# LSTM bias folded into the input weights, and end states of the warm-up kept in SBUF

### What is the reference?

```python
# _L0_gnn_ref, h = layernorm(x)
Wh = h @ W
e = leaky_relu(Wh @ a[:256] + (Wh @ a[256:]).T, 0.2)
e = e * mask + NEG * (1.0 - mask)            # mask = adj > 0, 8192 x 8192
x = x + elu(softmax(e, axis=1) @ Wh)
# _L0_ffn_ref, x = layernorm(x)[None]
x_proj = einsum('btd,gd->btg', x, W_ih) + b_ih + b_hh
def step(carry, xp):
    h, c = carry
    i, f, g, o = split(xp + h @ W_hh.T, 4)
    c = sigmoid(f) * c + sigmoid(i) * tanh(g)
    h = sigmoid(o) * tanh(c)
    return (h, c), h
g = argmax(hs @ W_lin.T + b_lin); w = g * hs
inc = cumsum(w); prefix = inc - w; suffix = inc[-1] - inc
out = x + 2.0 * hs + prefix * fw_att + suffix * bw_att
```

### What was edited?

The bias is taken into the input weights. With ones added to each transposed normalised row (in the activation that copies it from PSUM), a product with the weights W' = W + (b - colsum(W)) / 256 gives xn W + b, because the row sums to zero. The column sums are made in the prologue by a product with ones. The end states of the warm-up are copied into a tile in SBUF, and the shifted states are taken up inside the first main tile.

```diff
-        bias = sb("bias", [P, G4], BF16)
+        ends = sb("ends", [P, 2, D])
...
-                            nc.vector.tensor_scalar(t[:, :, lo:hi], t[:, :, lo:hi], scale * f, None, ALU.mult)
+                            nc.vector.tensor_scalar(t[:, :, lo:hi], t[:, :, lo:hi], scale * f, None, ALU.mult).then_inc(wih_scaled, 1)
...
-                follow(v.tensor_copy(pieces, gates[:, :]), 3)
-                v.tensor_scalar(xp[:, :], pieces, ident[:, 0:1], None, ALU.mult)
-                follow(v.tensor_tensor(gates[:, :], gates[:, :], pieces, ALU.subtract), 4)
-                follow(v.tensor_copy(pieces, gates[:, :]), 5)
-                v.scalar_tensor_tensor(out=xp[:, :], in0=pieces, scalar=ident[:, 1:2], in1=xp[:, :], op0=ALU.mult, op1=ALU.add)
-                follow(v.tensor_tensor(gates[:, :], gates[:, :], pieces, ALU.subtract), 6)
-                follow(v.tensor_copy(pieces, gates[:, :]), 7)
-                v.scalar_tensor_tensor(out=bias[:, :], in0=pieces, scalar=ident[:, 2:3], in1=xp[:, :], op0=ALU.mult, op1=ALU.add)
+                dve.wait_ge(row_sum_mm, 1)
+                follow(v.tensor_tensor(gates[:, :], gates[:, :], ps_gg[:, :], ALU.subtract), 3)
+                for k in range(KD):
+                    v.scalar_tensor_tensor(out=wih[:, k, :], in0=gates[:, :], scalar=1.0 / D, in1=wih[:, k, :],
+                                           op0=ALU.mult, op1=ALU.add).then_inc(bias_step, 1)
...
+                pe.wait_ge(wih_scaled, 2)
+                for h in range(2):
+                    for k in range(KD):
+                        last = nc.tensor.matmul(ps_g[h], ones, wih[:, k, h * HALF:(h + 1) * HALF], start=k == 0, stop=k == KD - 1)
+                last.then_inc(row_sum_mm, 1)
...
-                    nc.scalar.copy(xnT[:, :, :].rearrange("p k q -> p (k q)"), ps_x[:, 0:D]).then_inc(xnT_ready, 1)
+                    nc.scalar.activation(xnT[:, :, :].rearrange("p k q -> p (k q)"), ps_x[:, 0:D], ACT.Identity,
+                                         bias=ONE, scale=1.0).then_inc(xnT_ready, 1)
...
+                    if isinstance(n, int) and n == WARM + 1:
+
+                        act.wait_ge(shift_mm, 1)
+                        nc.scalar.copy(hT[:, :, :].rearrange("p k q -> p (k q)"), ps_h[:, 0:D]).then_inc(shifted_h, 1)
...
-                    act.wait_ge(h_ready, WARM)
-                    act.dma_start(end_dram[0], h2[:, :]).then_inc(end_stored, 16)
-                    act.dma_start(end_dram[1], c2[:, :]).then_inc(end_stored, 16)
-                    act.wait_ge(shift_mm, 1)
-                    nc.scalar.copy(hT[:, :, :].rearrange("p k q -> p (k q)"), ps_h[:, 0:D]).then_inc(shifted_h, 1)
+                    pass
...
+                    if isinstance(n, int) and n == WARM + 1:
+
+                        dve.wait_ge(shift_mm, 1)
+                        v.tensor_copy(c2[:, :], ps_x[:, D:2 * D]).then_inc(shifted, 1)
+                        dve.wait_ge(shifted, 1)
                     if prev:
                         new_cell(m)
...
-                    dve.wait_ge(end_stored, 32)
-                    dve.wait_ge(shift_mm, 1)
-                    v.tensor_copy(c2[:, :], ps_x[:, D:2 * D]).then_inc(shifted, 1)
+                    dve.wait_ge(h_ready, WARM)
+                    v.tensor_copy(ends[:, 0, :], h2[:, :])
+                    v.tensor_copy(ends[:, 1, :], c2[:, :])
...
-                    nc.tensor.matmul(ps_g[h], ones_b[:, :], bias[:, h * HALF:(h + 1) * HALF], start=True, stop=False)
                     for k in range(KD):
-                        last = nc.tensor.matmul(ps_g[h], xnT[:, k, :], wih[:, k, h * HALF:(h + 1) * HALF], start=False, stop=k == KD - 1)
+                        last = nc.tensor.matmul(ps_g[h], xnT[:, k, :], wih[:, k, h * HALF:(h + 1) * HALF], start=k == 0, stop=k == KD - 1)
...
+                            if isinstance(n, int) and n == WARM + 1:
+                                pe.wait_ge(shifted_h, 1)
                             h_product(m)
...
-                    pe.wait_ge(shifted, 1)
-                    pe.wait_ge(shifted_h, 1)
...
-                sp.dma_start(x_in[:, 0, :], end_dram[0]).then_inc(end_in, 16)
-                sp.dma_start(x_in[:, 1, :], end_dram[1]).then_inc(end_in, 16)
                 sp.wait_ge(bases_back, 16 * WARM)
-                sp.wait_ge(end_in, 32)
```

More of the change, by code:

```diff
@@ L66, in adj_ffn_kernel @@
     x1_dram = nc.dram_tensor("x1_dram", [P, L, D], F32, kind="Internal").ap()
-    end_dram = nc.dram_tensor("end_dram", [2, P, D], F32, kind="Internal").ap()
     base_dram = nc.dram_tensor("base_dram", [P, L, D], F32, kind="Internal").ap()
@@ L118, in adj_ffn_kernel @@
         spread = sb("spread", [P, SETS, SETS])
-        ones_b = sb("ones_b", [P, P], BF16)
         flag = sb("flag", [P, 2], I32)
@@ L141, in adj_ffn_kernel @@
         TOP = col(56, SETS)
+        ONE = col(53)
         x_all = wh
@@ L162, in adj_ffn_kernel @@
         st_out = w1[:, :].rearrange("p (a b) -> p a b", a=2)
-        pieces = other[:, 3072:3072 + G4 // 2].bitcast(BF16)
         BACK = 4
@@ L187, in adj_ffn_kernel @@
         bias_step, table_step = sem("bias_step"), sem("table_step")
+        wih_scaled, row_sum_mm = sem("wih_scaled"), sem("row_sum_mm")
         wa_ready, part_ready = sem("wa_ready"), sem("part_ready")
@@ L261, in _ @@
                 nc.gpsimd.memset(BIG, 1e30).then_inc(consts, 1)
-                nc.gpsimd.memset(ones_b[:, :], 1.0).then_inc(consts, 1)
+                nc.gpsimd.memset(ONE, 1.0).then_inc(consts, 1)
                 nc.gpsimd.memset(wh[:, :, D:D + 1], 1.0).then_inc(consts, 1)
@@ L380, in _ @@
                 dve.wait_ge(cs_mm, 1)
-                nc.vector.tensor_copy(csum[:, :], ps_g[0][:, 0:D])
+                nc.vector.tensor_copy(csum[:, :], ps_o[0][:, 0:D])
             @block.tensor
@@ L420, in _ @@
                 last.then_inc(stT_mm, 1)
+                pe.wait_ge(wih_scaled, 2)
[3 more added lines that the diff above has]
+                last.then_inc(row_sum_mm, 1)
                 pe.wait_ge(part_ready, L + 1)
-                nc.tensor.matmul(ps_g[0][:, 0:D], ones, part_sum, start=True, stop=True).then_inc(cs_mm, 1)
+                nc.tensor.matmul(ps_o[0][:, 0:D], ones, part_sum, start=True, stop=True).then_inc(cs_mm, 1)
         xi_loaded = [sem("xi_loaded0"), sem("xi_loaded1")]
@@ L443, in adj_ffn_kernel @@
         shift_mm, shifted, shifted_h = sem("shift_mm"), sem("shifted"), sem("shifted_h")
-        shift_made, end_stored = sem("shift_made"), sem("end_stored")
+        shift_made = sem("shift_made")
         x1_free, x1_added = sem("x1_free"), sem("x1_added")
@@ L1019, in adj_ffn_kernel @@
         last_added = sem("last_added")
-        bases_back, end_in, tables = sem("bases_back"), sem("end_in"), sem("tables")
+        bases_back, tables = sem("bases_back"), sem("tables")
         parts = [(0, 2 * D), (2 * D, 3 * D), (3 * D, G4)]
@@ L1207, in _ @@
                 v = nc.vector
-                v.tensor_tensor(x_in[:, 0, :], x_in[:, 0, :], h2[:, :], ALU.subtract)
-                v.tensor_tensor(x_in[:, 1, :], x_in[:, 1, :], c2[:, :], ALU.subtract).then_inc(differ, 1)
+                v.tensor_tensor(ends[:, 0, :], ends[:, 0, :], h2[:, :], ALU.subtract)
+                v.tensor_tensor(ends[:, 1, :], ends[:, 1, :], c2[:, :], ALU.subtract).then_inc(differ, 1)
                 dve.wait_ge(differ, 1)
-                v.tensor_reduce(out=DMX[:, 0:1], in_=x_in[:, :, :], axis=AX.XY, op=ALU.max,
+                v.tensor_reduce(out=DMX[:, 0:1], in_=ends[:, :, :], axis=AX.XY, op=ALU.max,
                                 apply_absolute_value=True).then_inc(differ, 1)
```

### Where does the old version spend its time?

One profiled execution on the slowest core, in us unless ns is written; L12 is line 12 of the kernel. 1 busy time (PEld: TensorE's weight loads), 2 busy tenths in 40 slices (PEclk: granted clock), 3 DMA queues, 4 the chain that ended last, 5 costly groups with the idle time before them and its releaser, 6 DMA issues. The chain is left out here.

```text
span 2835.8 us, 40648 instructions
## 1 busy us (share of the span) xinstructions
PE 2632.5 (93%) x11024; PEld 1995.3 (70%) x11024; DVE 2349.3 (83%) x3395; ACT 2089.0 (74%) x3107; POOL 431.0 (15%) x634
## 2 busy tenths in 40 slices
PE   4669999999999999999899999999999999987993
PEld 3557777777777777777677777777777777764662
DVE  4589999999999999999789999989999999853444
ACT  2488888888888888888788888888888888832331
POOL 3400000000000000000011111111111111223552
PEclk9879999999999999999999999999999999998996
DMA  9135555555555555555555555555555555512334
GB/s 253 33 92 141 141 139 136 135 133 133 134 133 134 133 135 140 141 133 141 136 131 131 130 133 144 135 144 142 135 130 130 130 135 143 137 61 74 117 122 137
DMA packets 107491, 371.10 MB, mean 131 GB/s; under 512 B 24512, under 2 KB 58304, under 8 KB 74560
## 3 DMA queue, kind: packets, MB, share of 16 engines
q1 hardware_dynamic: 91392, 320.35, 47.3%
q0 software_dynamic: 13824, 46.15, 4.2%
q10 hardware_dynamic: 2240, 4.20, 0.5%
HBM read 315.76 MB, written 54.85 MB: 131 GB/s over the span
## 5 line engine op out<-in xcount | busy, mean ns | idle before, releaser
L929 PE MATMUL ps_o<-wh,turnd 128*128 128x257 f32 x8192 | 1849.3, 381 | 23.4 <-DVE turnd L776 14.4
L929 PEld LDWEIGHTS ps_o<-wh,turnd 128*128 128x128 f32 x8192 | 1537.3, 190 | 296.1 <-issue 60.3
L637 ACT ACTIVATE ex<-raw,small 128x512 f32<-128x512 f32 x1024 | 678.0, 710 | 285.1 <-DVE small L762 285.1
L769 DVE TENSOR_TENSOR raw<-ex,raw 128x1024 f32<-128x1024 f32 x512 | 613.1, 1218 | 124.2 <-ACT raw L641 118.2
L641 ACT ACTIVATE raw<-raw,small 128x512 f32<-128x512 f32 x1024 | 676.1, 708 | 0.0
L739 DVE CUSTOM_DVE_ANT_0 raw<-t_sb,raw 128x2048 f32<-128x2048 f32 x256 | 583.3, 2279 | 60.0 <-ACT raw L627 53.2
L776 DVE STREAM_TRANSPOSE turnd<-raw 128x2048 f32<-128x2048 f32 x256 | 589.6, 2304 | 2.5 <-PE ps_o L929 2.4
L627 ACT ACTIVATE raw<-raw,small 128x2048 f32<-128x2048 f32 x256 | 503.6, 1992 | 74.6 <-DMA raw<-adj 58.6
L951 PE MATMUL ps_g<-wih,xnT 128*128 128x512 f32 x512 | 241.5, 594 | 0.0
L960 PE MATMUL ps_g<-whh,hT 128*128 128x512 f32 x512 | 230.2, 592 | 1.2 <-ACT xp L658 1.2
L538 POOL TENSOR_TENSOR small<-small 128x1 f32<-128x1 f32 x64 | 44.2, 691 | 916.7 <-DVE small L818 916.7
(11 more groups left out here) (176 smaller groups left out, 1836.0 us busy)
## 6 DMA issues: line engine op xcount, KB each, us to landing
raw<-adj SPq DMA_DIRECT2D x1024, 256.0 KB, 8.8
xp_dram<-xp POOLq DMA_DIRECT2D x64, 512.0 KB, 2.9
raw<-xp_dram SPq DMA_DIRECT2D x32, 512.0 KB, 3.5
wh<-x SPq DMA_DIRECT2D x32, 256.0 KB, 11.0
x_in<-x SPq DMA_DIRECT2D x64, 128.0 KB, 5.7
x_dram<-x POOLq DMA_DIRECT2D x64, 128.0 KB, 2.0
out<-wh SPq DMA_DIRECT2D x8, 1024.0 KB, 7.8
base_dram<-base POOLq DMA_DIRECT2D x32, 128.0 KB, 2.0
```

The lines of the kernel that those rows point to most:

```text
L637: nc.scalar.activation(ex[:, h, g % 2, :], raw[:, u, g, c * W:(c + 1) * W], ACT.Exp, bias=BOUND1[u][:, g:g + 1], scale=1.0)
L769: v.tensor_tensor(both, ex[:, h, :, :], both, ALU.max).then_inc(merged, 1)
L929: last = nc.tensor.matmul(ps_o[u][:, 0:D + 1], turnd[:, c % 2, b * P:(b + 1) * P], wh[:, c * BQ + b, 0:D + 1], start=c == 0 and b == 0, st ...
```

### How fast was the old version?

| what | value |
|---|---|
| time of the profiled execution | 2837.51 us |
| its span | 2835.8 us |
| TensorE (PE) busy | 2632.5 us, 93% |
| VectorE (DVE) busy | 2349.3 us, 83% |
| ScalarE (ACT) busy | 2089.0 us, 74% |
| GpSimd (POOL) busy | 431.0 us, 15% |
| mean granted clock of TensorE | 0.977 |

### What happened to the run time?

The edit hardly moved the run time (-0.49%).

The changed kernel takes 2824.41 us, the median of 5 runs (2823.07 to 2826.26), against 2838.64 us (2837.12 to 2839.19) for the kernel before beside it. The ratio is 0.9951, with a 95% interval of 0.9937 to 0.9964: 14.2 us less.

What follows compares the result with a forecast made beforehand. ScalarE and VectorE were taken to pace each other in the tile loop, with slack on TensorE. Last tiles 0.9, transition 8.6 and prologue 4 sum to 13.5 us, so 2838.8 - 13.5 = 2825.3 us; range 2814 to 2831 us.

Steps and rivals of the forecast that it cites:

- The fold gains nothing in the steady tiles: Steady tiles: without 128 bias matmuls of 49.4 us, TensorE only waits longer for the transposed rows; gain counted as 0.
- closed ring: Tile loop: ScalarE waits for VectorE's bounds, VectorE for ScalarE's mask, 13.20 us apart; these two engines pace each other.
- slack: Tile loop: TensorE, busy above nine tenths, still has room; it idled 24.4 us over the run ahead of the bias product.
- The transition: Between warm and main tiles: removing VectorE's idle stop of 7.66 us and its aftermath, less two added copies, nets about 8.6 us.
- a further 1.5 us: Transition: estimated cost to VectorE, in that tile, of TensorE coming back late after the stop.
- The two copies within SBUF: Transition: copies added by the change, estimated to cost 0.3 us each.
- The prologue: Prologue: VectorE's bias splitting of 7.84 us becomes 3.7 us of work, net gain about 4 us.
- the condition named in the forecast: End of the prologue: the gain of about 4 us holds unless the loads of the score lines end the block instead.
- The last tiles: Last tiles, where nothing else runs beside TensorE: the fold of the bias gains about 0.9 us.
- the two misses that the forecast named: Whole kernel: a table reload on ScalarE giving 2851 us, or TensorE setting the period giving about 2798 us.
- reload a table in each tile: ScalarE's Identity activation with bias reloads a table, stretching the ring 0.4 us in 64 tiles: 2851 us; slower overall had 0.04.
- TensorE set the period: Tile loop: the opposite miss, TensorE setting the period after all, would give about 2798 us; no chance of its own.

### Why was the prediction right, and where its terms were off?

The change took the LSTM bias into the input weights (which removes two bfloat16 bias products of TensorE from every tile and shortens their preparation in the prologue) and kept the end states of the warm-up in SBUF (which removes a stop of VectorE and TensorE at the transition from warm to main tiles). The measured 2824.4 us stand beside a forecast of 2825 us, and the main cause is the one that was forecast: the stop at the transition between the warm and the main tiles. Taken away alone, with every bias product left in, it gave 9.0 us (2827.71 against 2836.75 us); the fold of the bias, alone, gave 4.0 us (2832.76 us).

**The fold gains nothing in the steady tiles.** The argument was that ScalarE and VectorE wait for each other once a tile in a closed ring, and that TensorE, though busy for 93% of the span, has slack. (TensorE does hand VectorE a small product ahead of the bounds once a tile, but in the steady tiles no wait for it is shown.) The tile takes 36.51 us before and 36.52 us after. The runs bear it out: an operation of 0.34 us added to VectorE in each tile lengthened the tile by 0.34 us and the kernel by 21 us; two matmuls, 0.86 us together, added to TensorE left the tile at 36.51 us, and the kernel's 3.7 us more are within the noise. TensorE's slack was small all the same, about 1.0 us in a tile of the changed kernel, of which 0.2 us remained. The Trainium skill, page "Perfetto Trace Analysis", section "Identifying the Most-Contended Engine", says that the busy share of matmuls is not a good measure of how close TensorE is to its limit, because they are pipelined, and that the share of peak arithmetic and the busy share of the weight loads serve instead, while for the other engines their occupancy does. The numbers here agree as to which engine comes first: the weight loads stand at 70% and VectorE at 83%, and it was VectorE whose work counted. Shares alone did not say that ScalarE has a part in it; the two waits did.

**The transition, forecast at 8.6 us, gave 8.97 us.** VectorE had been idle for 7.66 us, until the end states were in DRAM, and a further 1.5 us were estimated for TensorE coming back late. From one guard to the next 46.15 us became 37.18 us. The two copies within SBUF were put at 0.3 us each; they cost 0.41 us together, because the next operation starts about 0.20 us after each one's start. Without them, and with the bias products left in, the gain was 9.38 us: 7.66 us of idle time and 1.72 us behind it. What lies behind it can be seen in the traces. Before, TensorE stood for 8.90 us and then took 12.16 us for the next 48 matmuls, and VectorE later waited 1.20 us for TensorE's product ahead of the bounds; in the changed kernel the same 48 matmuls took 10.60 us, and no such wait is shown (two lines before, one changed):

```profile
1375.52 12.16 PE L929 MATMUL ps_o<-wh,turnd 128*128 128x257 f32 x48 [8.90 <-DVE c L913]
1397.15 0.17 DVE L752 TENSOR_REDUCE small<-ps_t 128x4 f32<-128x16 f32 x1 [1.20 <-PE ps_t L936]
```

```profile
1360.49 10.60 PE L935 MATMUL ps_o<-wh,turnd 128*128 128x257 f32 x48
```

TensorE's granted clock was 0.50 in the first 2 us after the stop, 0.75 in the next 2 us and 1.00 from there on; in the changed kernel it was 1.00 over these matmuls. So TensorE took 1.56 us more for the same matmuls behind the stop, at the lower clock. The length of TensorE's tile had a small part: with the bias products gone and the stop kept, VectorE waited 0.92 us there instead of 1.20 us.

**The prologue, forecast at 4 us, gave 3.45 us by the change itself.** The bias work of VectorE shrank as computed, from 7.85 us (129.31 to 137.16) to 3.61 us (126.92 to 130.53), 4.24 us. What took 0.8 us of that back was the condition named in the forecast, that the loads of the score lines might end the block: with VectorE done at 131.90, the main block began only at 132.95, where before it had begun 0.28 us after VectorE's last operation. That it was the loads is read from the order of the two, not from a run of its own. The row sum on TensorE was done beside earlier VectorE work, as forecast, in three of the four traces that have it; in the one with work added to VectorE it held VectorE up by 1.02 us. The trace shows 5.84 us for the prologue; the other 2.39 us lie ahead of any changed work, and they are not a gain of the change. The point where they end, the scaling of the input weights, came at 123.65 us in the kernel before and at 119.91 us in the one with only the stop taken away, whose code up to there is the same; all six traces lie between these two.

**The last tiles were mis-sized.** The forecast gave them 0.9 us, TensorE's full saving in two tiles. The next to last full tile did gain 0.43 us, as TensorE alone sets it: with 0.86 us more per tile on TensorE that tile took 33.99 us for 33.13 us. The last one came out 0.91 us longer. These are windows of either kernel around the last input product, of 10 us each (busy us of TensorE, its weight loads, VectorE, ScalarE and GpSimd, granted clock, DMA share, GB/s), first before, then changed:

```profile
2540.00:2550.00 10.00, 3.71 (x7) 1.67 (x8) 4.38 (x8) 1.09 (x3) 4.64 (x7) 0.66 0.07 26
```

```profile
2525.40:2535.40 10.00, 3.62 (x6) 1.68 (x7) 4.19 (x8) 1.19 (x3) 4.63 (x7) 0.57 0.08 27
```

In both, the granted clock was low there after TensorE had idled for 8.23 us; it came back later in the changed kernel, whose input product took 5.98 us there and 3.70 us in a steady tile (TensorE's timeline in the changed kernel):

```profile
606.25 3.70 PE L956 MATMUL ps_g<-wih,xnT 128*128 128x512 f32 x8 [0.56 <-ACT xnT L653]
...
2532.46 5.98 PE L956 MATMUL ps_g<-wih,xnT 128*128 128x512 f32 x8 [0.56 <-ACT xnT L653]
```

The kernel before, with only the stop taken away and the bias products left in, has a last tile of 31.39 us, as long as the changed kernel's 31.32 us and 0.98 us longer than the 30.41 us of the kernel before, though the code of this tile is the same in these two. With only the bias folded the last tile took 30.75 us. So the length of this tile varies by about 1 us from one execution to the next, the missing bias products are not the cause of the longer tile, and a saving of 0.43 us in it cannot be told apart from that.

So the sum of the change's own terms is 3.45 + 8.97 + 0.43 = 12.9 us where 13.5 us were forecast. The two kernels that each hold one half gave 13.0 us together. The measured 14.2 us, with an interval of 10.2 to 17.9 us, agree with both, and the closeness of 2824.4 to 2825 us owes something to luck: the traces differ by 2.39 us that are no gain of the change and by 0.91 us that are no loss of it. Neither of the two misses that the forecast named came about. ScalarE's activation that now copies the transposed rows and adds the ones was feared to reload a table in each tile; it took 0.45 us where the copy took 0.35 us, with no table load in it, and the period stood. Nor did TensorE set the period, which would have gained some 27 us more.

### What carries over to other kernels?

Before a matmul is removed for its busy time, look for the closed ring: two engines that each wait for the other once a tile. Work off the ring is free as long as it fits into that engine's slack; work on it is paid once for each tile. Read the slack of TensorE from starts and not only from the wait shown: here 0.56 us of waiting was shown in a tile, and 0.86 us of work still went in without moving the period. A stop that happens once, with all engines behind it, can be worth more than an operation that happens 128 times: here 9 us against 4 us.

### What did the runs show of the hardware?

The granted clock of TensorE fell in the prologue of some of these traces and not of others, and at different moments. In the kernel before it was 0.65 from 70 to 74 us and 0.64 from 94 to 98 us; in the changed kernel it was 0.50 from 30 to 40 us, where TensorE was busy for 4.17 us of the 10 us, and 1.00 from 50 to 122 us. The windows of TensorE alone (busy us, granted clock, DMA share, GB/s), before, then changed:

```profile
70.00:74.00 4.00, 3.05 (x10) 0.65 0.76 240
...
94.00:98.00 4.00, 3.30 (x11) 0.64 0.00 0
```

```profile
70.00:74.00 4.00, 2.15 (x12) 1.00 0.00 0
...
94.00:98.00 4.00, 4.00 (x22) 1.00 0.00 0
```

Up to the scaling of the input weights the six traces ran from 119.91 to 123.65 us, a spread of 3.7 us, as large as the whole effect of the fold. The order is that of the clock: the three traces with 1.00 in every window of 10 us up to 120 us reached this point at 119.91, 119.92 and 120.74 us, the changed kernel at 121.26 us, one with 0.83 from 70 to 80 us at 122.21 us, and the kernel before, with its two falls, at 123.65 us. That the clock is the cause is likely by this order and was not tested by a run. A slice at 0.50 beside slices at 1.00 agrees with the two states, 1.2 and 2.4 GHz, that the Trainium skill gives on its page "TensorE: Matmul & The Clock Gate", section "What's actually happening"; windows between the two values are read here as means over both.

The two stores of the end states, 128 KB each, took 9.9 and 10.5 us from issue to landing in the kernel before, while stores of the same size from GpSimd took 2.0 us in the median. Over the 8.90 us in which TensorE stood, the DMA engines were busy for a share of 0.81. Why these two took so long was not tested.
